# Router logits taken from the widened W2 product, second normalisation moved to ScalarE

### What does this kernel compute?

```python
xn   = layernorm(x)
h    = relu(concat(xn[dst], xn[src] - xn[dst]) @ W1 + b1)    # one row per edge, 512 wide
x    = x + segment_sum(h @ W2 + b2, dst) / (deg + 1e-8)
y    = layernorm(x)                     # the layer's own normalisation
z    = layernorm(y) * gamma + beta      # the expert layer's
logits = z @ Wr + br                    # 8 experts, the best 2 of them, softmax over these
out  = x + sum over the 2 experts of w_e * (gelu(z @ W1[e] + b1[e]) @ W2[e] + b2[e])
```

### What was edited?

With A the summed rows, the new row is x + (A W2 + deg b2)/deg, so its product with (gamma times Wr) is a sum of three parts. The kernel now makes W2 (gamma Wr) once and appends its 8 columns to W2, so that a tile's W2 product has 264 columns, the last 8 of which are the edges' share of the logits. x's share comes out of the half steps in the edge loop in the same way, from 8 more columns beside W1, and is multiplied by the first normalisation's standard deviation. Mean and root of the second normalisation, beta and br are put in by five steps ahead of the selection (`finish_logits`). The turning of the normalised rows and the router's matmuls leave the tile stage. Three more half steps (`P_HALVES` to `HALVES`) turn W2 and make the product and the column sums.

ScalarE normalises the second rows in one operation, without gamma and beta; the expert stage applies these where it copies the turned rows (`copy_tok`). W2 and the x tiles 20 to 24 are loaded at other places of the edge loop. The parts of the selection are now tiles 0 to 9, 10 to 17 and 18 to 24. All `keep_awake` matmuls are gone.

```diff
...
+        w_wide = sb("w_wide", [P, KH * (D + NEXP)])
+        w2g = w_wide[:].rearrange("p (k d) -> p k d", k=KH)
+        w1d = w_wide[:, 0:KD * (H + NEXP)].rearrange("p (k h) -> p k h", k=KD)
+        gain_rows = sb("gain_rows", [P, KD, 3, NEXP])
+        gain_sum = sb("gain_sum", [P, 3, NEXP])
...
+        b2g = rows_sb[:, 0, :]
+        gain_T = sb("gain_T", [P, 3, KD])
...
-        def keep_awake(pe, n):
-            for _ in range(n):
-                pe.matmul(deg_ps[:, 0, :], ident[:], ident[:].unsqueeze(1).to_broadcast([P, KH, P]), start=True, stop=True)
...
-        HALVES = PARTS * (NT - READY)
+        P_HALVES = PARTS * (NT - READY)
+        HALVES = P_HALVES + KD + 1
+        w2_turned = [x_all[:, NT - 5 + 2 * k:NT - 3 + 2 * k, :].rearrange("p a d -> p (a d)") for k in range(KD)]
...
+                for k, v in enumerate((gamma, beta, g_b2)):
+                    sp.dma_start(gain_T[:, k, :], v.rearrange("(k p) -> p k", p=P), allow_slow_non_contiguous=True).then_inc(s_gload, 16)
+                W2_AT = ADD_PERIOD * P_HALVES // GROUP + 2
                 for q in range(REL_RING, NG):
                     sp.wait_ge(s_ohT, after(q - REL_RING))
                     load_rel(sp, q)
-                    if q % GROUP == 1 and q // GROUP <= NT:
+                    if q % GROUP == 1 and q // GROUP <= NT - 5:
                         load_x(q // GROUP - 1)
-                sp.dma_start(w2g[:], g_w2.rearrange("(k p) d -> p k d", p=P)).then_inc(s_w2g, 16)
+                    if q == W2_AT:
+                        sp.wait_ge(s_half_ps, P_HALVES)
+                        sp.dma_start(w2g[:, :, 0:D], g_w2.rearrange("(k p) d -> p k d", p=P)).then_inc(s_w2g, 16)
+                        load_x(NT - 1)
+                for t in range(NT - 5, NT - 1):
+                    load_x(t)
...
-                sp.dma_start(gam, bcast(gamma, D)).then_inc(s_gload, 16)
-                sp.dma_start(bet, bcast(beta, D)).then_inc(s_gload, 16)
...
+                def gain_columns():
+                    dve.wait_ge(s_gload, 16 * 5)
+                    for k in range(KD):
+                        for n, (rows, by) in enumerate(((wr_sb[:, k, :], 0), (wr_sb[:, k, :], 1), (gain_rows[:, k, 0, :], 2))):
+                            if n == 2:
+                                dve.wait_ge(s_gain, 2 * k + 1)
+                            ins = dve.tensor_scalar(gain_rows[:, k, n, :], rows, gain_T[:, by, k:k + 1], None, ALU.mult)
+                            if n != 1:
+                                ins.then_inc(s_gain, 1)
+                        dve.tensor_copy(w1d[:, k, H:H + NEXP], gain_rows[:, k, 0, :]).then_inc(s_gcols, 1)
                 def low_half(m):
                     wait_after(dve, s_hi, step_at["half", m])
+                    full = z_bank[step_at["half", m] % FIRST_RING]
+                    if P_HALVES <= m < HALVES - 1:
+                        wait_after(dve, s_lo, step_at["half", m] - 1)
+                        dve.sem_inc(s_lo, 1)
+                        return
+                    if m == HALVES - 1:
+                        dve.tensor_copy(gain_sum[:], full[:, KH * NEXP:(KH + 3) * NEXP].rearrange("p (n e) -> p n e", n=3)).then_inc(s_gain, 1)
+                        dve.wait_ge(s_gain, 2 * KD + 1)
+                        dve.tensor_tensor(gain_sum[:, 1, :], gain_sum[:, 1, :], br_sb[:], ALU.add)
+                        dve.tensor_copy(w2g[:, :, D:], full[:, 0:KH * NEXP].rearrange("p (k e) -> p k e", k=KH)).then_inc(s_lo, 1)
+                        return
+                    n = H // PARTS
+                    if m % PARTS == PARTS - 1:
+                        dve.tensor_scalar(x_gain[:, READY + m // PARTS, :], full[:, n:n + NEXP],
+                                          std[:, READY + m // PARTS:READY + m // PARTS + 1], None, ALU.mult)
+                    if m == PARTS - 1:
+                        for k in range(READY):
+                            dve.tensor_scalar(x_gain[:, k, :], full[:, n + (1 + k) * NEXP:n + (2 + k) * NEXP], std[:, k:k + 1], None, ALU.mult)
                     dve.tensor_tensor(half_of(p_lo, m), half_bank(m), half_of(p_hi, m).bitcast(F32), ALU.subtract).then_inc(s_lo, 1)
...
+                        actv.activation(w2_turned[m - P_HALVES], z_bank[step_at["half", m] % FIRST_RING], ACT.Copy).then_inc(s_hi, 1)
...
                     n = H // PARTS
-                    for k in range(KD):
-                        ins = pe.matmul(half_bank(m), x_all[:, READY + m // PARTS, k * P:(k + 1) * P],
-                                        w1d[:, k, m % PARTS * n:(m % PARTS + 1) * n], start=(k == 0), stop=(k == KD - 1))
+                    full = z_bank[step_at["half", m] % FIRST_RING]
+                    if m == HALVES - 1:
+                        wait_after(pe, s_hi, step_at["half", m - 1])
+                        for h in range(KH):
+                            for k in range(KD):
+                                pe.matmul(full[:, h * NEXP:(h + 1) * NEXP], w2_turned[k][:, h * P:(h + 1) * P], gain_rows[:, k, 0, :],
+                                          start=(k == 0), stop=(k == KD - 1))
+                        for k in range(KD):
+                            ins = pe.matmul(full[:, KH * NEXP:(KH + 3) * NEXP], ones_mat[:], gain_rows[:, k, :, :],
+                                            start=(k == 0), stop=(k == KD - 1))
+                    elif m >= P_HALVES:
+                        pe.wait_ge(s_w2g, 16)
+                        d = (m - P_HALVES) * P
+                        for h in range(KH):
+                            ins = pe.transpose(full[:, h * P:(h + 1) * P], w2g[:, h, d:d + P], ident[:])
+                    else:
+                        last = m % PARTS == PARTS - 1
+                        if m == PARTS - 1:
+                            pe.wait_ge(s_gcols, KD)
+                            for r in range(READY):
+                                for k in range(KD):
+                                    pe.matmul(full[:, n + (1 + r) * NEXP:n + (2 + r) * NEXP], x_all[:, r, k * P:(k + 1) * P], w1d[:, k, H:H + NEXP],
+                                              start=(k == 0), stop=(k == KD - 1))
+                        at = m % PARTS * n
+                        for k in range(KD):
+                            ins = pe.matmul(full[:, 0:n + (NEXP if last else 0)], x_all[:, READY + m // PARTS, k * P:(k + 1) * P],
+                                            w1d[:, k, at:at + n + (NEXP if last else 0)], start=(k == 0), stop=(k == KD - 1))
                     ins.then_inc(s_half_ps, 1)
...
+                then(dve.tensor_tensor(score[:, :, :], degr[:].unsqueeze(2).to_broadcast([P, NT, NEXP]),
+                                       gain_sum[:, 2, :].unsqueeze(1).to_broadcast([P, NT, NEXP]), ALU.mult))
+                now()
+                then(dve.tensor_tensor(x_gain[:], x_gain[:], score[:, :, :], ALU.add))
+                now()
                 def residual(t):
                     dve.wait_ge(s_gnn, t + 1)
+                    dve.scalar_tensor_tensor(out=logit[:, t, :], in0=agg_ps[:, t % 2, D:D + NEXP], scalar=rdeg[:, t:t + 1],
+                                             in1=x_gain[:, t, :], op0=ALU.mult, op1=ALU.add).then_inc(s_logit, 1)
...
-                def offset(t):
+                    dve.reciprocal(rstd2[:, t:t + 1], std2[:, t:t + 1]).then_inc(s_rstd, 1)
+                def negate(t):
                     dve.wait_ge(s_rstd, t + 1)
...
+                    dve.scalar_tensor_tensor(out=nmr2[:, t:t + 1], in0=mv2[:, t, 0:1], scalar=-1.0, in1=rstd2[:, t:t + 1],
+                                             op0=ALU.mult, op1=ALU.mult).then_inc(s_nmr2, 1)
+                def finish_logits(n, t0, t1):
+                    part = slice(t0, t1)
+                    shape = [P, t1 - t0, NEXP]
+                    if n == 0:
+                        dve.wait_ge(s_var, t1)
+                        then(dve.tensor_tensor(top[:, 2, part], mv[:, part, 0], mv2[:, part, 0], ALU.subtract))
+                    if n == 1:
+                        then(dve.tensor_tensor(score[:, part, :], top[:, 2, part].unsqueeze(2).to_broadcast(shape),
+                                               gain_sum[:, 0, :].unsqueeze(1).to_broadcast(shape), ALU.mult))
+                    if n == 2:
+                        dve.wait_ge(s_logit, t1)
+                        then(dve.tensor_tensor(logit[:, part, :], logit[:, part, :], score[:, part, :], ALU.add))
+                    if n == 3:
+                        dve.wait_ge(s_rstd, t1)
+                        then(dve.tensor_tensor(logit[:, part, :], logit[:, part, :], rstd2[:, part].unsqueeze(2).to_broadcast(shape), ALU.mult))
+                    if n == 4:
+                        then(dve.tensor_tensor(logit[:, part, :], logit[:, part, :], gain_sum[:, 1, :].unsqueeze(1).to_broadcast(shape), ALU.add))
...
-                STEPS = 11
-                PART1, PART2 = 9, 20
-                dve.wait_ge(s_gload, 16 * 4)
```

(119 more changed lines are left out.)

39 lines of the change are left out of this document (7 added, 32 removed).

### Where does the old version spend its time?

How to read it: one execution, slowest core, us unless ns; L and a number is a source line. 1 busy time by engine, 2 the same in 40 slices (tenths; PEclk the granted TensorE clock), 3 DMA queues, 4 the chain that set the end, 5 groups by cost and what they waited for, 6 DMA issues and landing times. The chain is left out here.

```text
span 921.0 us, 17640 instructions
## 1 busy us (share of the span) xinstructions
PE 846.7 (92%) x4140; PEld 657.9 (71%) x4141; DVE 636.7 (69%) x1624; ACT 604.3 (66%) x1336; POOL 616.4 (67%) x625
## 2 busy tenths in 40 slices
PE   6998999899999989899998998799988999999997
PEld 3446676666676666667666765589856999999996
DVE  6846888888888888788888877577785333333332
ACT  4426888888888888889988888644444444433442
POOL 2317777777777777777777777398025678776774
PEclk9997999999999999999999999999979999999999
DMA  8548887878878887877778878357721344444443
GB/s 252 174 151 236 243 243 239 249 240 246 238 245 240 243 242 243 245 241 239 240 240 240 245 242 253 88 184 227 212 94 41 54 74 76 75 73 71 76 70 43
DMA packets 87255, 169.56 MB, mean 184 GB/s; under 512 B 13604, under 2 KB 53166, under 8 KB 87096
## 3 DMA queue, kind: packets, MB, share of 16 engines
q0 software_dynamic: 43696, 122.23, 48.2%
q1 hardware_dynamic: 42488, 45.00, 16.5%
q10 hardware_dynamic: 944, 0.92, 0.4%
HBM read 147.12 MB, written 21.37 MB: 183 GB/s over the span
## 5 line engine op out<-in xcount | busy, mean ns | idle before, releaser
L974 POOL DMA_INDIRECT gath<-q_rows,idx_t x408 | 390.7, 958 | 138.8 <-issue 99.4
L1040 DVE SCALAR_TENSOR_TENSOR h_lo<-bank,h_hi 128x512 fp32r<-128x512 f32 x327 | 220.7, 685 | 44.8 <-ACT h_hi L1175 42.3
L1175 ACT ACTIVATE h_hi<-bank 128x512 fp32r<-128x512 f32 x327 | 191.1, 597 | 37.8 <-DVE bank L1035 17.1
L1163 ACT ACTIVATE bank<-gath 128x512 f32<-128x512 f32 x286 | 173.0, 605 | 18.8 <-DMA gath<-q_rows,idx_t 14.9
L1325 PE MATMUL agg_ps<-h_hi,oh 128*128 128x512 f32 x408 | 162.1, 397 | 0.2 <-DVE h_lo L1040 0.2
L1326 PE MATMUL agg_ps<-h_lo,oh 128*128 128x512 f32 x408 | 161.5, 396 | 0.0
L1305 PE MATMUL bank<-p_hi,ohT 128*128 x286 | 124.1, 434 | 39.1 <-ACT bank L1163 36.0
L1894 POOL DMA_INDIRECT out<-y_out,sca_i x56 | 94.2, 1682 | 48.0 <-DMA out<-y_out,sca_i 19.1
L1947 ACT ACTIVATE actT<-bank,b1T 128x128 f32<-128x128 f32 x224 | 63.8, 367 | 85.1 <-PE bank L1981 85.1
L1305 PEld LDWEIGHTS bank<-p_hi,ohT 128*128 128x128 f32 x286 | 54.2, 190 | 89.2 <-issue 81.2
L1306 PE MATMUL bank<-p_lo,ohT 128*128 x286 | 113.7, 397 | 0.0
(11 more groups left out here) (264 smaller groups left out, 1265.2 us busy)
## 6 DMA issues: line engine op xcount, KB each, us to landing
rows_sb<-rel_blocks SPq DMA_DIRECT2D x102, 128.0 KB, 4.3
fw<-in_L_ffn_W SPq DMA_DIRECT2D x16, 512.0 KB, 4.7
gath<-q_rows,idx_t POOLq DMA_INDIRECT x408, 4.4
q_rows<-q_buf SPq DMA_DIRECT2D x25, 256.0 KB, 2.4
out<-x_all SPq DMA_DIRECT2D x28, 128.0 KB, 3.1
x_all<-in_x SPq DMA_DIRECT2D x25, 128.0 KB, 2.5
xm_rows<-xt SPq DMA_DIRECT2D x25, 128.0 KB, 2.3
x_all<-in_x SPq DMA_DIRECT2D x2, 640.0 KB, 10.5
```

Source lines behind the costliest of these rows:

```text
L974: pool.indirect_dma_start(out=gath[:, j % RING, :], out_offset=None, in_=q_rows[:, :], in_offset=bass.IndirectOffsetOnAxis(ap=idx_t[:, j:j ...
L1040: dve.scalar_tensor_tensor(out=h_lo[:, j % LO_RING, :], in0=z_of(slot0, j), scalar=0.0, in1=h_hi[:, j % HI_RING, :].bitcast(F32), op0=ALU. ...
L1163: actv.activation(z_of(slot0, j), gath[:, j % RING, :], ACT.Copy).then_inc(s_seed, 1)
L1175: actv.activation(h_hi[:, j % HI_RING, :], z_of(slot0, j), ACT.Relu).then_inc(s_hi, 1)
```

### What were the times without the change?

| | before |
|---|---|
| median of 3 runs | 925.03 us (923.2 to 927.7) |
| profiled execution, its own time | 922.85 us |
| its span | 921.0 us |
| PE / weight load / DVE / ACT / POOL busy | 92% / 71% / 69% / 66% / 67% |
| mean granted TensorE clock | 0.985 |

### What happened to the run time?

Change in run time: -1.1%.

| | before | after |
|---|---|---|
| median | 924.12 us | 913.29 us |
| ratio, 95% interval | | 0.9886 [0.9861, 0.9912] |
| span of the profiled execution | 921.0 us | 911.1 us |

What follows compares the result with a forecast made beforehand. It took TensorE to set the tile stage's pace; -13 (tile stage) - 3 (chain after the last tile) + 5 (edge loop) + 1 (clock) = -10 us, giving 915 us, range 905 to 924.

Steps and rivals of the forecast that it cites:

- The tile stage: Stage finishing the 25 node tiles: TensorE's interval falls from 2.78 to about 2.25 us, 25 x 0.53 = 13 us less.
- would just fit: Tile stage: VectorE loses two 256-wide operations, gains two small ones and up to three selection steps, fitting into 2.25 us.
- The chain behind the last tile: Last residual to masked choice, 8.8 us before: turn, copy and router hops leave, five small steps enter, 3 us off.
- The edge loop: Edge loop: TensorE waits little, so added turns, matmuls, wider halves and ring steps mostly show, 5 us more.
- The clock: Around the selection: without the filler matmuls a lower clock adds 1 us.
- The slow side: Stores and expert loads hold tiles, saving only 4 us; edge loop loses 15 us to VectorE waits: 935 us; slower 0.09.

### Why was the prediction right, and where its terms were off?

**The main cause.** The change takes the turning of the normalised rows and the router's matmuls off TensorE, which set the pace of the stage that finishes the 25 node tiles. A tile took 2.78 us before and takes 2.22 us after, and the stage from the first to the last residual went from 64.1 to 54.6 us: 9.5 of the 9.9 us that lie between the two profiles (10.8 between the medians). With just these turns and matmuls put back on TensorE, on constant data that nobody reads, the kernel took 924.37 us, as slow as before, and the stage 65.4. With just them taken out of the kernel before (the choice of experts is then another one), it took 912.96 us, as fast as after.

**The tile stage: mechanism right, size too large.** I forecast 2.25 us a tile and 25 x 0.53 = 13 us less; the pace was met, the multiplication failed. In the kernel before the removed work only began four tiles behind the first product, and the turns of the last tiles came behind the last product, in the stretch that I counted by itself. Its first four intervals sum to 8.8 us (after: 9.1), so only 20 intervals could shrink: they went from 55.35 to 45.52 us, which is 9.8. Some of these 20 are 2.4 to 2.5 us instead of 2.22, because ScalarE's new normalisation stands ahead of the copy that TensorE's next product needs.

**VectorE.** I wrote that VectorE's remaining work would just fit. It did, but inside the stage the relief was not needed: without the routing work, the kernel before ran most of its products 2.16 us apart with VectorE's two 256-wide operations in place. With the normalisation back on VectorE, as one operation, the kernel after took 913.96 us beside 913.13 us of its control (the kernel after with one register operation more, which all the experiment kernels carry), no difference that can be told. That part of the change gains nothing as it stands; with ScalarE's normalisation one tile later the kernel took 910.8 us, and the last 20 intervals 44.0 us instead of the control's 45.6.

**The chain behind the last tile: size right, reason wrong.** I took 3 us off because the turn, the copy and the router's product leave that chain, while five small steps come in. From the last residual to the masked choice it went from 8.8 to 6.2 us, 2.6 less. But in the kernel before with the turns, copies and router products taken out, and VectorE's order left as it was, the chain still took 8.6 us: these hops were not what it waited for. VectorE was at work for 8.1 of the 8.9 us there before, and for 5.0 of 6.2 after. In the kernel before, all eleven selection steps for tiles 9 to 19 and the normalising of two tiles stand behind the last residual; in the kernel after, the second part of the selection is done by then but for one step. That this order is what gave the 2.6 us is read from the traces, and no run changed it alone.

**The edge loop: the term that was too large.** I forecast 5 us for the added steps, since TensorE seemed to have little idle time there. Between the two profiles the loop's end moved by 0.2 us. With all the added work left out the kernel took 911.15 us beside the control's 913.13, 2.0 us less by the medians and 0.8 by the ratios to the kernel before, and over twelve traces the loop ends 2.6 us later on average with the added work than without it: some 1 to 3 us. A busy TensorE was the wrong sign to read by itself. GpSimd issues the loop's 408 gathers one every 1.25 us, and the last one starts at 580.0 us before, at 579.8 after, and at 580.3 with the added work left out. With gathers of half the rows (one every 1.20 us) the last one starts at 566.8 and the loop ended 4.4 us earlier, so the work of the slots is the next limit, close behind. One more matmul in each of the 46 half steps, by estimate some 20 us of TensorE work, made the kernel 12.7 us slower than its control: about a third was absorbed and the rest showed. That the gathers lead is the reading that fits these runs; by how much is not measured sharply.

**The clock.** I added 1 us for the missing fillers. The first expert block lost 2.1 us, at a granted clock of 0.50 behind 4 us in which TensorE was busy for 0.4, and the placing of the rows 0.7 us (0.2 in the control, which has the same instructions, so little of that is shown to be the clock's); the first product itself came 0.7 us sooner, since no fillers stand ahead of it. That is 2.1 us between the two profiles. Put back as they were, the fillers gave 912.62 us beside the control's 913.13, nothing that can be told: of the 1.9 us that the clock gave back in the first block, the fillers behind the stage's barrier took 1.2. The granted clock stood at 0.50 or 1.00 wherever a stretch was not mixed, which is 1.2 or 2.4 GHz. The Trainium skill, TensorE: Matmul & The Clock Gate, Part 1, lists these two states for an idle and a busy TensorE, and the trace agrees.

**The slow side.** I gave as the strongest way to a slower kernel that the faster tiles would be held by their stores and expert loads. That did not happen: with GpSimd's two operations left out of the stage every interval but the last was 2.21 or 2.22 us, with all the loads in place.

**The sum.** Forecast: -13 - 3 + 5 + 1 = -10. Measured between the two profiles: -9.5 - 2.6 + 0.2 + 2.1, and -0.1 in small pieces, makes -9.9. The total was close by luck: the tile stage's gain was forecast 3.5 us too large, and beside it the edge loop's cost was forecast too large as well, by almost 5 us in these two profiles and by 2 to 4 us over all the runs.

### What carries over to other kernels?

Where one engine sets a stage's pace, read the pace as the distance between two starts of the same instruction, and count the intervals that really hold what is removed: the filling and emptying of a software pipeline don't. An engine that is busy nearly all the time need not be what holds a loop; look for one that issues at a constant distance whatever the others do. Before a small difference is read from one pair of traces, see how far the same stretch spreads over traces of kernels that are alike there: the end of this loop spreads by 4.4 us. Work that is moved to a third engine must not be put ahead of what the pacing engine waits for next, and fillers for the clock belong where the engine is sure to stand idle, not behind a barrier.

### What was not expected?

VectorE's operations with two inputs were held up while GpSimd computed. The 1-element product of mean and reciprocal took 143 ns in the median and up to 484, and at most 159 with GpSimd's work left out of the stage, while the statistics over 256 elements, with one input, took at most 430 ns with GpSimd's work and 429 without it. The Trainium skill, GPSIMD Engine Reference, section 1 (Specifications), says that GpSimd shares its interfaces to the on-chip memory with VectorE and that they contend where VectorE's instruction has two inputs there; the trace agrees, and adds the size. By itself that cost nothing; it became 0.2 to 0.3 us of an interval only through the order of ScalarE's work.

A gather of 64 rows held GpSimd for 0.90 us in the median and one of 128 rows for 0.95, with 0.30 us between two in both: the cost is by the gather, hardly by the row.

The best kernel that was run, ScalarE's normalisation one tile later and fillers only in TensorE's idle stretches, took 909.3 us, ratio 0.9845 [0.983, 0.986] to the kernel before.
